# Layer 1's neighbour gather in two row tiles by image, and the last residual adds of layer 3 on VectorE

## The chip, the cores and the metric

One core of a Trainium2 chip runs the whole kernel. The metric is the device time of one execution in microseconds; the median of three runs is given.

## The reference

Four layers work one after the other on x of shape (8, 128, 64, 64), each as x = x + layer(group_norm(x)). Layer 0 is a deformable attention, layer 2 a sum of depthwise convolutions with a 1x1 mix, layer 3 four recurrent sweeps over rows and columns. The change touches layers 1 and 3. Layer 1 takes, for each pixel, the 3x3 neighbours (reflected at the border), weighs the most similar of them and adds the weighted sum to a group norm of the pixel; a small FFN follows:

```python
sim = jnp.einsum('bcp,bckp->bkp', cn, pn)
...
wts = jnp.exp(top_sim) * mask
wts = wts / jnp.sum(wts, axis=1, keepdims=True)
pat_sorted = jnp.take_along_axis(patches, order[:, None, :, :], axis=2)
out = jnp.einsum('bckp,bkp->bcp', pat_sorted, wts).reshape(B, C, H, W)
enhanced = out + _group_norm(x, gn_weight, gn_bias)
h = jax.nn.relu(jnp.einsum('oi,bihw->bohw', w1, enhanced) + b1[None, :, None, None])
ffn = jnp.einsum('oi,bihw->bohw', w2, h) + b2[None, :, None, None]
return enhanced + ffn
```

Layer 3's last sweep goes leftward over the columns, and its result gets the residual x added before it is stored.

## The kernel before

All times are those of float32 work. A matmul in float32 is run as two passes, so the profile counts each twice; transposes are one pass.

**Layer 1** (`layer1`, L1026) holds two images at a time, one in partitions 0 to 63 and one in 64 to 127 once they are transposed (a partition is then a column x of an image, the free axis rows and channels). A pass t of its main loop prepares pair t (t = 0 to 3) and gathers pair t-1 (t = 1 to 4) side by side; a pass has eight steps c, each a block of eight image rows. This text calls these passes stages. Between two stages `weights` (L1650) on VectorE turns dot products into the neighbours' weights `wsrc`, and four DMAs shift them by a partition (L1348, L1349).

Preparing block c: `norm` on ScalarE (L1498), `turn` on PE (transposes, L1424) with `copy_turned` on ScalarE (L1510), `shift` on SP (eight DMAs, L1287 to L1290), then products on GpSimd (`prod_up`, `prod_right`), VectorE (`side_prods`) and ScalarE (`square`, L1533), and their sums on VectorE (L1640, L1644). The products and sums of a block are made one step later.

Gathering block c: for each of its eight rows, `build` multiplies the mask `diag` (128x9x128) with a row's weights into `wdiag`, nine 128x128 matrices, of which four rows fit (`SLOTS`); rows 0, 2, 3, 5, 6 are built on VectorE (L1593), rows 1, 4, 7 on GpSimd (L1364). PE (`gather`, L1438) multiplies the staged rows `stage` (a copy by VectorE, L1600) with them: 72 matmuls of 128 columns in full 128-row form, in which half of each matrix is zero, since a matrix holds the blocks of both images. `gn_affine` on ScalarE (L1542) makes scale * x + shift from the residual block `xres` at the end of the step; `enhance` on VectorE (L1610) adds it to the gathered rows in PSUM a step later. The FFN of block c-1 (`hidden` L1447, `relu` L1518, `down` L1453, `copy_ffn` L1526) runs in step c between the gathers. `result` on GpSimd (L1384, L1386) adds `enh` and `xres` of block c-2, and SP stores it.

Each engine runs its list in order and waits on semaphores. SP's list in a step is `load_block`, `load_res`, `shift`, `store` of block c-2. `xres` has two slots, so a load waits for the result of two blocks before:

```python
def load_res(t, c, u):
    g = (t - 1) * STEPS + c
    wait(sp, res_ready, (g - 1) * 2)
    apart(sp, c)
    sp.dma_start(xres[:, u, :, :], image(x_in, t - 1, c)).then_inc(res_loaded[u], 16)
```

PE's list in a step is gather of rows 0 and 1, `hidden(c-1, 0)`, `turn(c)`, gather 2 and 3, `down(c-1, 0)`, `hidden(c-1, 1)`, gather 4 and 5, `down(c-1, 1)`, gather 6 and 7.

**Layer 3** (`layer3`, L2150) holds all eight images in `state` and runs two halves of four images in turn; half 0 leads by `LEAD` = 5 steps, so half 1 runs its last five steps alone. The right half of the columns gets its residual from GpSimd during the sweep (L2296). The left half of images 0 to 3 gets it from GpSimd when half 0 is through (L2302), that of images 4 to 7 from VectorE at the very end (L2367). ScalarE's queue loads the residuals into four slots as they come free (L2287), SP stores each image in two parts (L2224).

Of the kernel before, what the change touches and what calls it, by code (L numbers as in the profile page):

```python
# [1025 lines left out]
def layer1(nc, sh, x_in, w, out):  # L1026
# [11 lines left out]
    SLOTS = 4  # L1038
    BY_DVE, BY_POOL = (0, 2, 3, 5, 6), (1, 4, 7)
    ROUND = float(3 << 22)  # L1040
    with ExitStack() as ctx:
# [20 lines left out]
        wsrc = mem.sbuf("wsrc", [C, K2, H])  # L1062
        edge = mem.sbuf("edge", [C, 4])
        diag = mem.sbuf("diag", [C, K2, C])
        wdiag = mem.sbuf("wdiag", [C, SLOTS, K2, C])
        stage = mem.sbuf("stage", [C, 2, ROWS + 2, C])
        xres = mem.sbuf("xres", [C, 2, 2, CHUNK])
        affine = mem.sbuf("affine", [C, 2, CHUNK])
# [15 lines left out]
        with ExitStack() as sctx:  # L1084
# [32 lines left out]
            def _(pool):  # L1117
# [4 lines left out]
                pool.memset(wsrc[:, :, :], 0.0)  # L1122
# [6 lines left out]
                for b in range(2):  # L1129

                    for k in range(K2):
                        part = diag[64 * b:64 * b + 64, k, 64 * b:64 * b + 64]
                        chain.link(pool.affine_select(out=part, in_=part, compare_op=ALU.not_equal, fill=1.0, base=-(k % 3 - 1),
                                                      pattern=[[-1, W]], channel_multiplier=1))
# [60 lines left out]
        gather_ps = [[mem.psum(f"gather_ps{u}{half}") for half in range(2)] for u in range(2)]  # L1195
# [24 lines left out]
        diag_dve = mem.sem("diag_dve")  # L1220
        diag_pool = mem.sem("diag_pool")
        row_done = mem.sem("row_done")
        affine_ready = mem.sem("affine_ready")
# [15 lines left out]
        def rows_of(t, r, n):  # L1239

            return xt[:, t % 2, bass.ds(r, n), :]

# [28 lines left out]
        def _(sp):  # L1271
# [32 lines left out]
            for t in range(PAIRS + 1):  # L1304
# [10 lines left out]
                if t < PAIRS:  # L1315
# [28 lines left out]
                    by_dx = lambda ap, dx: ap.rearrange("p (e d) y -> p e d y", d=3)[:, :, dx, :]  # L1344
                    for b in range(2):
                        p = 64 * b
                        lo, hi = slice(p, p + 63), slice(p + 1, p + 64)
                        sp.dma_start(by_dx(wsrc[hi, :, :], 2), by_dx(sim[lo, :, :], 2)).then_inc(weights_shifted, 16)  # L1348
                        sp.dma_start(by_dx(wsrc[lo, :, :], 0), by_dx(sim[hi, :, :], 0)).then_inc(weights_shifted, 16)  # L1349
# [6 lines left out]
        def _(pool):  # L1356
            def build(t, c, *rows):
                g = (t - 1) * STEPS + c
                pool.wait_ge(weights_shifted, WS * t)
                for y in rows:  # L1360

                    wait(pool, row_done, g * ROWS + (y + 1 - SLOTS))
                    apart(pool, c)
                    pool.tensor_tensor(wdiag[:, y % SLOTS, :, :], diag[:, :, :],  # L1364
                                      wsrc[:, :, bass.ds(c * ROWS + y, 1)].to_broadcast([C, K2, C]), ALU.mult).then_inc(diag_pool, 1)

# [21 lines left out]
            for t in range(PAIRS + 1):  # L1388
                def step(c, u):
                    if t >= 1:  # L1390
                        build(t, c, 1)
                    if second_before(t, c):
                        result(c + ((t - 1) * STEPS - 2), u, 0)
                    if t >= 1:
                        build(t, c, 4)
# [4 lines left out]
                    if t >= 1:  # L1400
                        build(t, c, 7)
# [10 lines left out]
        def _(pe):  # L1412
# [14 lines left out]
            def gather(t, c, u, rows):  # L1427
                g = (t - 1) * STEPS + c
                for y in rows:
                    if y == 0:  # L1430
                        pe.wait_ge(staged, g + 1)

                        wait(pe, enh_ready, (g - 1) * 2)
                    for ready, own in ((diag_dve, BY_DVE), (diag_pool, BY_POOL)):
                        if y in own:
                            pe.wait_ge(ready, g * len(own) + (own.index(y) + 1))
                    for k in range(K2):
                        last = pe.matmul(gather_ps[u][y // 4][:, y % 4 * C:(y % 4 + 1) * C], stage[:, u, y + k // 3, :],  # L1438
                                         wdiag[:, y % SLOTS, k, :], start=(k == 0), stop=(k == K2 - 1))
                    last.then_inc(row_done, 1)  # L1440

            def hidden(g, u, b):
                pe.wait_ge(enh_ready, g * 2 + 2)
# [12 lines left out]
            for t in range(PAIRS + 1):  # L1456
                def step(c, u):
                    before = t >= 1 and not (isinstance(c, int) and t == 1 and c == 0)
                    g = (t - 1) * STEPS - 1 + c
                    if t >= 1:  # L1460
                        gather(t, c, u, (0, 1))
# [4 lines left out]
                    if t >= 1:  # L1466
                        gather(t, c, u, (2, 3))
# [23 lines left out]
        def _(act):  # L1491
# [43 lines left out]
            def gn_affine(t, c, u):  # L1535
                g = (t - 1) * STEPS + c
                act.wait_ge(res_loaded[u], (g + (2 - u)) * 8)

                wait(act, enh_ready, g * 2)
                for b in range(2):  # L1540
                    n = 2 * (t - 1) + b
                    act.activation(affine[:, b, :], xres[:, u, b, :], ACT.Identity, scale=gscale[:, n:n + 1],  # L1542
                                   bias=gshift[:, n:n + 1]).then_inc(affine_ready, 1)

            for t in range(PAIRS + 1):
# [4 lines left out]
                def step(c, u):  # L1550
                    before = t >= 1 and not (isinstance(c, int) and t == 1 and c == 0)
                    g = (t - 1) * STEPS - 1 + c
                    if t < PAIRS:
# [12 lines left out]
                    if t >= 1:  # L1566
                        gn_affine(t, c, u)
# [10 lines left out]
            g = PAIRS * STEPS - 1  # L1578
            for b in range(2):
# [4 lines left out]
        def _(dve):  # L1584
# [3 lines left out]
            def build(t, c, *rows):  # L1588
                g = (t - 1) * STEPS + c
                for y in rows:  # L1590

                    wait(dve, row_done, g * ROWS + (y + 1 - SLOTS))
                    dve.tensor_tensor(wdiag[:, y % SLOTS, :, :], diag[:, :, :],  # L1593
                                      wsrc[:, :, bass.ds(c * ROWS + y, 1)].to_broadcast([C, K2, C]), ALU.mult).then_inc(diag_dve, 1)

            def put_stage(t, c, u):
                g = (t - 1) * STEPS + c

                wait(dve, row_done, (g - 1) * ROWS)
                dve.tensor_copy(stage[:, u, :, :], rows_of(t - 1, c * ROWS, ROWS + 2)).then_inc(staged, 1)  # L1600

            def enhance(g, u):
                for half in range(2):
                    dve.wait_ge(row_done, g * ROWS + 4 * (half + 1))
                    if half == 0:
                        dve.wait_ge(affine_ready, g * 2 + 2)

                        wait(dve, res_half, (g - 1) * 2)
                    part = lambda ap: ap.rearrange("c b (y x) -> c y b x", x=W)[:, 4 * half:4 * half + 4, :, :]
                    dve.tensor_tensor(part(enh[:, u, :, :]), gather_ps[u][half][:, :].rearrange("c (y b x) -> c y b x", b=2, x=W),  # L1610
                                      part(affine[:, :, :]), ALU.add).then_inc(enh_ready, 1)
# [38 lines left out]
            def weights(t):  # L1650
# [72 lines left out]
                if t:  # L1723

                    dve.wait_ge(diag_pool, t * STEPS * len(BY_POOL))
                    dve.wait_ge(diag_dve, t * STEPS * len(BY_DVE))
                dve.tensor_copy(by_dx(wsrc[:, :, :], 1), by_dx(sim[:, :, :], 1)).then_inc(weights_ready, 1)

            for t in range(PAIRS + 1):
                if t >= 1:  # L1730
                    dve.wait_ge(weights_shifted, WS * t)

                def step(c, u):
                    before = t >= 1 and not (isinstance(c, int) and t == 1 and c == 0)
# [689 lines left out]
```

## Time and profile before

| | us |
|---|---|
| median of 3 runs | 6434.84 |
| lowest, highest | 6428.44, 6439.73 |
| the profiled execution | 6428.9 |
| its span | 6426.9 |

The rest of the document reads this one execution. PE is the matmul engine and PEld its weight loads, DVE is VectorE, ACT ScalarE, POOL GpSimd, SP the engine that issues most DMAs (SPq: its queue). A row of the timeline has the start in us, the length in us, engine, line, operation, the tiles written and read, the shape, how many instructions it merges, and in brackets the idle time before and who ended it. A row of the windows view has the stretch, its length, the busy time of PE, PEld, DVE, ACT and POOL (with instruction counts), the granted TensorE clock as a share of full (1.00 is 2.4 GHz, 0.50 is 1.2 GHz), the busy share of the DMA engines and GB/s. Ends of matmuls are modelled: a pass's length holds a tail that overlaps the next pass.

### The profile page before, as it was taken

The page shows a single profiled execution, that of the slowest core. Times are in us where ns is not written, and L with a number is a line of the kernel's source. Part 1 is how long each engine was busy: PE and PEld are TensorE (multiplying, and loading weights), DVE is VectorE, ACT ScalarE, POOL GpSimd, SP SyncE. Part 2 cuts the span into 40 slices and gives each one's busy share as a digit, 9 for nine tenths or more (in the row PEclk, how much of TensorE's full clock was granted, in tenths as well). Part 3 has the DMA queues.
Part 4 walks back from the last instruction along what each step waited for, and adds up shares of the span by engine and source line. Part 5 has one row for each costly group of instructions (what it writes and reads, how often), then busy time and mean ns, then how long its engine had stood idle before and what let it go on. Part 6 is the DMA issues. An engine that isn't in the chain of part 4 may idle for free. (4 is left out here: it accounts for less than half of the span.)

```text
span 6426.9 us, 129253 instructions
## 1 busy us (share of the span) xinstructions
PE 5265.2 (82%) x49774; PEld 4307.3 (67%) x49774; DVE 4264.0 (66%) x7220; ACT 2377.9 (37%) x4272; POOL 2582.3 (40%) x1460
## 2 busy tenths in 40 slices
PE   2878787878787877156859587999979999999997
PEld 1656565656555555044647465777779999999997
DVE  5767677777676767567768658999833333455565
ACT  1666666656565665122323126665510000000000
POOL 1535454445354544245747457888800000000021
PEclk9989898888898988588979798999989999999998
DMA  3000000000000000222223110110140000000034
GB/s 134 15 28 15 28 28 15 28 28 17 27 21 22 27 17 16 85 69 67 91 71 100 40 63 15 50 47 37 36 150 0 0 0 0 0 0 0 0 52 131
DMA packets 215659, 252.28 MB, mean 39 GB/s; under 512 B 157216, under 2 KB 158496, under 8 KB 208032
## 3 DMA queue, kind: packets, MB, share of 16 engines
q1 hardware_dynamic: 83872, 229.30, 10.2%
q10 hardware_dynamic: 131328, 16.78, 1.7%
q8 instruction: 298, 4.88, 0.3%
q14 instruction: 161, 1.32, 0.1%
HBM read 139.49 MB, written 67.11 MB: 32 GB/s over the span
## 5 line engine op out<-in xcount | busy, mean ns | idle before, releaser
L2332 DVE SCALAR_TENSOR_TENSOR l_state<-l_conv,l_state 128x256 f32 x500 | 292.4, 585 | 794.7 <-PE l_conv L2257 794.7
L527 POOL TENSOR_TENSOR l_probs<-l_probs,l_inv 128x1024 f32<-128x1024 f32 x256 | 493.0, 1931 | 567.9 <-DVE l_inv L937 567.3
L1438 PE MATMUL l_gather_ps<-l_wdiag,l_stage 128*128 128x128 f32 x4608 | 546.9, 279 | 163.9 <-DVE l_wdiag L1593 163.8
L1438 PEld LDWEIGHTS l_gather_ps<-l_wdiag,l_stage 128*128 128x128 f32 x4608 | 536.9, 195 | 208.0 <-issue 150.1
L2257 PE MATMUL l_conv<-l_carry_hi,l_taps_hi 128*128 128x248 f32 (+2 forms) x4500 | 628.5, 284 | 38.3 <-DVE l_carry_hi L2317 38.3
L2296 POOL TENSOR_TENSOR l_state<-l_state,l_xres 128x2048 f32<-128x2048 f32 x8 | 37.1, 4670 | 1475.7 <-DVE l_carry_lo L2319 1475.7
L2257 PE MATMUL l_conv<-l_carry_lo,l_taps_hi 128*128 128x248 f32 (+2 forms) x4500 | 622.8, 283 | 7.4 <-DVE l_carry_lo L2319 7.4
L2257 PE MATMUL l_conv<-l_carry_hi,l_taps_lo 128*128 128x248 f32 (+2 forms) x4500 | 627.7, 285 | 0.0
L2257 PEld LDWEIGHTS l_conv<-l_carry_hi,l_taps_hi 128*128 128x128 f32 x4500 | 580.4, 191 | 41.8 <-DVE l_carry_hi L2317 41.7
L2109 DVE SCALAR_TENSOR_TENSOR l_acc<-l_xpad,l_w,l_acc 128x1024 f32<-128x1024 f32 x448 | 574.5, 1289 | 14.8 <-ACT l_acc L2010 1.3
L1929 POOL TENSOR_TENSOR l_sum<-l_sum,l_prod 128x1024 f32<-128x1024 f32 x224 | 538.9, 2406 | 111.0 <-ACT l_prod L2026 92.3
L2257 PEld LDWEIGHTS l_conv<-l_carry_lo,l_taps_hi 128*128 128x128 f32 x4500 | 576.0, 189 | 8.7 <-DVE l_carry_lo L2319 8.7
L2257 PEld LDWEIGHTS l_conv<-l_carry_hi,l_taps_lo 128*128 128x128 f32 x4500 | 581.2, 191 | 0.0
L606 PEld LDWEIGHTS l_upper<-l_rows_T,l_hats 128*64 128x64 f32 x16384 | 516.4, 142 | 86.5 <-issue 84.7
L606 PE MATMUL l_upper<-l_rows_T,l_hats 128*64 128x64 f32 x16384 | 551.7, 228 | 0.0
L773 ACT ACTIVATE l_probs<-l_probs,l_shift 128x256 f32<-128x256 f32 x1024 | 506.9, 496 | 103.0 <-DVE l_shift L922 101.4
L590 PE MATMUL l_lower<-l_hats,l_rpe 32*128 32x256 f32 x4096 | 315.4, 424 | 262.8 <-issue 119.9
L517 POOL TENSOR_TENSOR l_hats<-l_table,l_place 128x1024 f32<-128x1024 f32 x256 | 499.2, 1950 | 0.0
L513 POOL TENSOR_TENSOR l_hats<-l_table,l_place 128x256 f32<-128x256 f32 x256 | 180.9, 706 | 765.4 <-PE l_upper L606 393.1
L898 DVE TENSOR_SCALAR l_hats<-l_hats 128x1280 f32<-128x1280 f32 x256 | 373.6, 1460 | 169.0 <-ACT l_hats L751 169.0
L1364 POOL TENSOR_TENSOR l_wdiag<-l_diag,l_wsrc 128x1152 f32<-128x1152 f32 x96 | 249.9, 2603 | 464.3 <-DMA l_wsrc<-l_sim 239.7
L590 PEld LDWEIGHTS l_lower<-l_hats,l_rpe 32*128 32x128 f32 x4096 | 203.9, 196 | 309.8 <-issue 223.1
(293 smaller groups left out, 9856.7 us busy)
## 6 DMA issues: line engine op xcount, KB each, us to landing
l_xleft<-l_xt SPq DMA_DIRECT2D x64, 283.5 KB
l_xright<-l_xt SPq DMA_DIRECT2D x64, 283.5 KB
stat_xs<-in_x SPq DMA_DIRECT2D x8, 2048.0 KB, 23.1
l_hats<-in_x SPq DMA_DIRECT2D x8, 2048.0 KB, 7.7
l_xraw<-in_x SPq DMA_DIRECT2D x8, 2048.0 KB, 8.6
after_layer<-l_xraw SPq DMA_DIRECT2D x64, 256.0 KB, 2.0
l_xblk<-after_layer SPq DMA_DIRECT2D x32, 512.0 KB, 4.6
l_xres<-after_layer SPq DMA_DIRECT2D x32, 512.0 KB, 4.4
```

What stands on the lines that cost most here:

```text
L517: pool.tensor_tensor(xhat(ky).rearrange("c (n i) -> c n i", i=W), grid.rearrange("c (n i) -> c n i", n=1).to_broadcast([C, KW, W]), place[ ...
L527: pool.tensor_tensor(part, part, inv[:, u, cols].rearrange("c (j o) -> c j o", o=1).to_broadcast([C, 4, KEYS]), ALU.mult).then_inc(scaled_ ...
L590: last = pe.matmul(bank[r][:, h * YHAT:(h + 1) * YHAT], rpe[rows, ky // 2, GROUP_HEADS * g + h, :], yhat(ky)[rows, :], start=True, stop=True)
L606: last = pe.matmul(bank[4 + half][64 * s:64 * s + 64, n * UNITS:(n + 1) * UNITS], xhat(ky)[:, k * W:(k + 1) * W], rows_T[:, ky % 2, k, 64 ...
L773: act.activation(probs[:, u, m, :], probs[:, u, m, :], ACT.Exp, scale=-1.0, bias=shift[:, u, m:m + 1], accum_out=sums[:, u, m:m + 1]).then ...
L898: dve.tensor_scalar(slot, slot, 1.0, 0.0, ALU.subtract, ALU.min).then_inc(hats_ready, 1)
L1364: pool.tensor_tensor(wdiag[:, y % SLOTS, :, :], diag[:, :, :], wsrc[:, :, bass.ds(c * ROWS + y, 1)].to_broadcast([C, K2, C]), ALU.mult).th ...
L1438: last = pe.matmul(gather_ps[u][y // 4][:, y % 4 * C:(y % 4 + 1) * C], stage[:, u, y + k // 3, :], wdiag[:, y % SLOTS, k, :], start=(k == ...
L1929: pool.tensor_tensor(part33(blk), part33(blk), rows(prod33[:, j % PRODUCTS, :]), ALU.add).then_inc(added33, 1)
L2109: last = dve.scalar_tensor_tensor(acc, src, tap, acc, op0=ALU.mult, op1=ALU.add)
L2257: last = pe.matmul(conv[h][:, 0:HB * W].rearrange("c (b w) -> c b w", b=HB)[:, :, lo:lo + ncol], w[:, s, k, :], carry[:, h, :, at:at + nco ...
L2332: dve.scalar_tensor_tensor(row, conv[h][:, 0:HB * W].rearrange("c (b w) -> c b w", b=HB), 0.0, row, op0=ALU.max, op1=ALU.add).then_inc(lin ...
```

## The change

In layer 1 the gather is turned round. It goes by source rows s = 0 to 9 in place of target rows: a source row serves up to three target rows, so its matmul has 64, 128 or 192 columns. Each image has its own 64 partitions as contraction and its own PSUM bank. `diag` becomes 128x3x64, `wdiag` holds all ten sources of a block, and VectorE alone builds them. PE's new `affine` opens each bank with two matmuls of `xres` by a diagonal matrix of the group norm's scales (`gdiag`, made once per stage by `scales`); the shift comes as the bias of `enhance`, which moves to ScalarE, as does the stage copy. `wsrc` is kept by source row, through a second tile `wout`.

In layer 3 the left residual adds of images 0 to 3 move from GpSimd to VectorE, behind each of half 1's last five steps, in two parts per image.

```diff
-                for b in range(2):
...
-                    for k in range(K2):
+                    for k in range(3):
...
-            def gather(t, c, u, rows):
+            def affine(t, c, u):
                 g = (t - 1) * STEPS + c
+                pe.wait_ge(res_loaded[u], (g + (2 - u)) * 8)
+                if isinstance(c, int) and c == 0:
+                    pe.wait_ge(gdiag_ready, t)
+                wait(pe, enh_ready, (g - 1) * 2)
+                for b in range(2):
+                    pe.matmul(gather_ps[u][b][:, :], gdiag[:, b, :], xres[:, u, b, :], start=True, stop=False)
+            def gather(t, c, u, *sources):
+                g = (t - 1) * STEPS + c
+                for s in sources:
+                    if s == 0:
+                        pe.wait_ge(staged, g + 1)
+                    pe.wait_ge(diag_built, g * SOURCES + (s + 1))
+                    first, final = targets(s)
+                    for dx in range(3):
+                        for b in range(2):
+                            at = slice(64 * b, 64 * b + 64)
+                            last = pe.matmul(gather_ps[u][b][:, (s - 2 + first) * W:(s - 1 + final) * W], stage[at, u, s, :],
+                                             wdiag[at, s, dx, first:final + 1, :].rearrange("p j x -> p (j x)"), start=False,
+                                             stop=(s == SOURCES - 1 and dx == 2))
                     last.then_inc(row_done, 1)
...
                     if t >= 1:
-                        gather(t, c, u, (0, 1))
+                        affine(t, c, u)
+                        gather(t, c, u, 0, 1)
...
-                        gather(t, c, u, (2, 3))
+                        gather(t, c, u, 2, 3, 4)
...
-                        gather(t, c, u, (4, 5))
+                        gather(t, c, u, 5, 6)
...
-                        gather(t, c, u, (6, 7))
+                        gather(t, c, u, 7, 8, 9)
...
+            def put_stage(t, c, u):
...
+                wait(act, row_done, (g - 1) * SOURCES)
...
+                act.activation(stage[:, u, :, :], rows_of(t - 1, c * ROWS, SOURCES), ACT.Copy).then_inc(staged, 1)
+            def enhance(t, c, u):
...
+                act.wait_ge(row_done, (g + 1) * SOURCES)
+                wait(act, res_half, (g - 1) * 2)
+                for b in range(2):
...
+                    act.activation(enh[:, u, b, :], gather_ps[u][b][:, :], ACT.Identity, bias=gshift[:, n:n + 1]).then_inc(enh_ready, 1)
...
-            def build(t, c, *rows):
+            def build(t, c, *sources):
...
+                for s in sources:
+                    first, final = targets(s)
+                    n = final + 1 - first
+                    wait(dve, row_done, (g - 1) * SOURCES + (s + 1))
+                    dve.tensor_tensor(wdiag[:, s, :, first:final + 1, :],
...
+                                      .to_broadcast([C, 3, n, W]), ALU.mult).then_inc(diag_built, 1)
...
+                for e in range(3):
+                    last = dve.tensor_copy(wout[:, 2 - e, :, e:e + H], sim[:, 3 * e:3 * e + 3, :])
+                link(last)
+                dve.tensor_copy(wsrc[:, :, 1, :], wout[:, :, 1, :]).then_inc(weights_ready, 1)
...
+                if parts[0] == (1, 3, STEPS[3] - LEAD) and len(parts) == 1:
+                    dve.wait_ge(lo_ready[0], BEFORE[3] + STEPS[3] + 1)
+                    for q in range(LEAD):
+                        step(1, 3, STEPS[3] - LEAD + q)
+                        if q < HB:
+                            add_left(2 * q, 2 * q + 1)
+                    continue
```

In a step ScalarE's list now begins with `put_stage(c)` and `enhance(c-1)`, and `gn_affine` is gone from its end. VectorE's list is build 0, 1, 2, `side_prods(c-1)`, build 3, 4, `side_sums`, build 5, 6, the sums that wait for ScalarE's and GpSimd's products, build 7, 8, 9, `stats(c-2)`. GpSimd's is `result(c-2, 0)`, `result(c-2, 1)`, `prod_up(c-1)`, `prod_right(c-1)`. SP's list is unchanged, and so are the slots of `xres`.

## Rows read from the trace of the kernel before

**Rows 1.** Windows view, layer 1, stages t=2 and t=4 (columns: see above).

```profile
3061.00:3284.00 223.00, 198.44 (x1344) 161.90 (x1344) 184.30 (x138) 74.49 (x107) 169.96 (x72) 0.98 0.31 99
3628.00:3827.00 199.00, 193.93 (x1296) 158.30 (x1296) 108.59 (x85) 47.83 (x70) 113.99 (x62) 0.98 0.15 45
```

**Rows 2.** Timeline, VectorE, stage t=2: two stage copies; start, length, engine, line.

```profile
3144.53 0.80 DVE L1600 COPY l_stage<-l_xt 128x1280 f32 x1
3171.94 0.81 DVE L1600 COPY l_stage<-l_xt 128x1280 f32 x1
```

**Rows 3.** Timeline, PE: FFN and gather passes of t=4, transposes of t=2.

```profile
3707.53 1.88 PE L1447 MATMUL l_hid_ps<-l_enh,l_w1T 128*128 128x512 f32 x4
3709.25 4.18 PE L1438 MATMUL l_gather_ps<-l_wdiag,l_stage 128*128 128x128 f32 x36
3127.65 0.66 PE L1424 MATMUL l_turn_ps<-all_ident,l_xnorm 128*128 128x128 f32 x4 [0.87 <-ACT l_xt L1510]
```

**Rows 4.** Timeline, PE, layer 0: passes on 32-row tiles, and the passes before.

```profile
1001.58 1.13 PE L621 MATMUL l_lower<-l_keys,l_q 32*128 32x256 f32 x8
2483.82 1.16 PE L606 MATMUL l_upper<-l_rows_T,l_hats 128*64 128x64 f32 x34
2484.91 1.15 PE L590 MATMUL l_lower<-l_hats,l_rpe 32*128 32x256 f32 x16
```

**Rows 5.** One line's view and groups by line; then the timeline, VectorE, t=2.

```profile
L1593 DVE TENSOR_TENSOR l_wdiag<-l_diag,l_wsrc x160: 1342/1964/3286, 2786.7 to 3803.4; 128x1152 f32<-128x1152 f32 x160
L1685 DVE TENSOR_TENSOR l_sim<-l_sim,l_inv_avg 128x576 f32<-128x576 f32 x4 | 3.0, 759 | 0.1
L1533 ACT ACTIVATE l_prod<-l_xt x32: 1043/1047/1057, 2606.8 to 3564.0; 128x1024 f32 x22, 128x1024 f32<-128x1024 f32 x10
3137.57 3.47 DVE L1640 TENSOR_REDUCE l_dots<-l_prod 128x1024 f32 x3 [3.62 <-ACT l_prod L1533]
```

**Rows 6.** Timeline of t=2, one line's view of L1384, and landing of L1297.

```profile
3128.15 2.27 POOL L1386 TENSOR_TENSOR l_res<-l_res,l_xres 128x512 f32<-128x512 f32 x1
3130.65 0.39 SPq L1297 DMA_DIRECT2D l_xres<-after_layer  x1
3139.61 1.88 PE L1453 MATMUL l_ffn_ps<-l_hid,l_w2T 128*128 128x512 f32 x4
3142.16 2.39 POOL L1384 TENSOR_TENSOR l_res<-l_res,l_enh 128x512 f32<-128x512 f32 x1
L1384 POOL TENSOR_TENSOR l_res<-l_res,l_enh x64: 1256/2246/2395, 2831.7 to 3827.6; 128x512 f32<-128x512 f32 x64
DMA to landing us min/median/max: 3.6/4.4/5.4
```

**Rows 7.** Timeline, PE, three waits; windows view behind two and in layer 0.

```profile
3143.47 4.76 PE L1438 MATMUL l_gather_ps<-l_wdiag,l_stage 128*128 128x128 f32 x38 [1.98 <-DVE l_wdiag L1593]
3907.84 2.07 PE L1976 MATMUL l_mix<-l_sum,l_w3T 128*128 128x512 f32 x2 [5.42 <-DVE l_lo L2139]
6365.32 2.27 PE L2257 MATMUL l_conv<-l_carry_hi,l_taps_hi 128*128 128x256 f32 x9 [3.84 <-DVE l_carry_hi L2317]
3907.80:3913.80 6.00, 5.96 (x12) 4.06 (x13) 3.71 (x3) 6.00 (x6) 3.97 (x2) 0.50 0.01 3
6365.30:6376.00 10.70, 7.77 (x33) 7.21 (x34) 8.02 (x4) 0.00 (x0) 10.70 (x3) 0.50 1.05 328
346.00:360.00 14.00, 14.00 (x60) 8.77 (x60) 7.67 (x37) 9.21 (x34) 6.72 (x4) 0.50 0.04 16
```

**Rows 8.** Timeline, VectorE, start and end of stage t=2 of layer 1.

```profile
3061.28 0.83 DVE L1600 COPY l_stage<-l_xt 128x1280 f32<-128x1280 f32 x1 [4.78 <-DMA l_wsrc<-l_sim]
3292.75 0.19 DVE L1654 COPY l_dots<-l_dots 128x63 f32<-128x63 f32 x1
```

**Rows 9.** Timeline, setup of layer 1: the matmul behind the selects.

```profile
2577.43 0.58 PE L1151 MATMUL l1s_ps<-l1s_mn,l_res 128*128 128x16 f32 x2 [5.03 <-POOLq L1139]
```

**Rows 10.** Windows view, the end of the kernel.

```profile
6395.00:6427.00 32.00, 0.00 (x0) 0.00 (x0) 9.90 (x9) 0.00 (x0) 0.00 (x0) 0.50 1.09 336
```

More of the change, by code:

```diff
@@ L1194, in layer1 @@
         turn_ps = [mem.psum("turn_ps")]
[L1195 removed]
+        gather_ps = [[mem.psum(f"gather_ps{u}{b}") for b in range(2)] for u in range(2)]
         hid_ps = [mem.psum(f"hid_ps{h}") for h in range(2)]
@@ L1425, in turn @@
                     last.then_inc(turned, 1)
-            def gather(t, c, u, rows):
+            def affine(t, c, u):
                 g = (t - 1) * STEPS + c
-                for y in rows:
-                    if y == 0:
-                        pe.wait_ge(staged, g + 1)
[L1433 to L1439, printed above, removed]
+                pe.wait_ge(res_loaded[u], (g + (2 - u)) * 8)
[8 more added lines that the diff above has]
+                    if s == 0:
+                        pe.wait_ge(staged, g + 1)
+                    pe.wait_ge(diag_built, g * SOURCES + (s + 1))
[6 more added lines that the diff above has]
+                                             stop=(s == SOURCES - 1 and dx == 2))
                     last.then_inc(row_done, 1)
             def hidden(g, u, b):
-                pe.wait_ge(enh_ready, g * 2 + 2)
+                pe.wait_ge(enh_ready, g * 2 + (b + 1))
                 for h in range(2):
@@ L1586, in _, with scales @@
             link = chain.link
-            def build(t, c, *rows):
+            def build(t, c, *sources):
                 g = (t - 1) * STEPS + c
[L1590 to L1611, printed above, removed]
+                for s in sources:
[3 more added lines that the diff above has]
+                    dve.tensor_tensor(wdiag[:, s, :, first:final + 1, :],
+                                      diag[:, :, :].rearrange("p d (o x) -> p d o x", o=1).to_broadcast([C, 3, n, W]),
+                                      wsrc[:, first:final + 1, :, bass.ds(c * ROWS + s, 1)].rearrange("p j d o -> p d j o")
+                                      .to_broadcast([C, 3, n, W]), ALU.mult).then_inc(diag_built, 1)
+            def scales(t):
+                wait(dve, row_done, (t - 1) * STEPS * SOURCES)
+                for b in range(2):
+                    n = 2 * (t - 1) + b
+                    last = dve.tensor_scalar(gdiag[:, b, :], sh.ident[:, :], gscale[:, n:n + 1], None, ALU.mult)
+                last.then_inc(gdiag_ready, 1)
             def stats(t, c, u):
@@ L2296, in _ @@
                 pool.tensor_tensor(half, half, xres[:, b % SLOTS, :, :], ALU.add).then_inc(right_added, 1)
-            for b in range(HB):
-                pool.wait_ge(lo_ready[0], BEFORE[3] + STEPS[3] + 1)
-                pool.wait_ge(res_loaded[b % SLOTS], 16 * ((B + b) // SLOTS + 1))
-                half = state[:, b, :, 0:MID]
-                pool.tensor_tensor(half, half, xres[:, b % SLOTS, :, :], ALU.add).then_inc(left_added[0], 1)
         @block.vector
```

106 lines of the change are left out of this document (43 added, 63 removed).

## The prediction

> **What bounds the kernel now.** I read the busy windows by stage first. Layer 1 holds nearly the whole change: four stages (t = 1 to 4) gather pair t-1, eight blocks each; in t = 1 to 3 the next pair is prepared beside it. PE is busy 89% of stage t=2 and 97% of t=4, at the upper level of its clock but for each stage's start [rows 1]. The distance from one stage copy to the next gives the period of a block in t=2: 27.41 us [rows 2]. In t=4 PE's work alone makes it: 144 gather passes of 128 columns, 4.18 us for 36 with a 0.17 us tail, so 0.111 each, are 16.0; 16 passes of 512 columns at 0.43 (1.88 us for four with the tail) are 6.9; together 22.9 [rows 3]. In t=2 the transposes and waits for VectorE's diagonals come on top.
>
> **Gather matmuls.** Columns per block stay 9,216 (24 target rows x 3 dx x 2 images x 64, against 8 x 9 x 128), but each matmul uses 64 rows, so two can run side by side. Rows for that: eight 256-column passes on two 32-row tiles of layer 0 took 1.13 us, a step of 0.108; sixteen on four tiles took 1.15, a step of 0.052 [rows 4]. Alone such a pass needs 0.213 (256 of the 0.43 per 512). Two tiles thus halve the time, four quarter it. I take 3 n x 0.111 us for a source with n targets, but n=2's price for n=1, where weight loads set the pace: 1.3 us for sources 0-1, 3.0 for 2-4, 2.0 for 5-6, 2.3 for 7-9. That is 8.6 for 16.0. If the tiles didn't overlap it would be 16.0; I take overlap, since the 64-row pairs alternate as those passes do. The Trainium skill, "Trainium Kernel Development and Optimization", Best Practices, says always to tile to 128 partitions. By that rule 64-row matmuls waste half the array and the sum below would be +172 us, by the rows it is +50; the trace speaks against the rule, for layer 0's small tiles overlap.
>
> **Affine on PE.** Four passes of 512 columns: 1.72 us more per block. It replaces two ScalarE operations.
>
> **Mode changes.** Between 64-row and full tiles there are eight per block. Where layer 0 goes from L606 to L590, the last L606 pass ends about as the first L590 pass starts [rows 4]: a drain of about 0.15 us plus an unhidden weight load, 0.2 together; bounds 0 and 0.4. That is 1.6 us of each block.
>
> **VectorE and GpSimd.** A build shrinks from 1,152 elements to 192, 384 or 576; 576 with a broadcast operand take 0.76 us [rows 5], so a block's ten take at most 6.4 us (0.34 and 0.55 for the shorter, by length). They replace five of 1.96 on VectorE [rows 5], where two enhances and the stage copy go too. VectorE falls well under the period, GpSimd loses its three builds. ScalarE gains the stage copy (about 1.3, by length from its 1.05 us square [rows 5]) and two enhances, each of half the square's length, loses two affines; it has room. PE stops bounding by its work: it would need about 22.8 us in t=1 to 3 (18.2 to the last FFN matmul, then until 20.3 for build 7, held behind the three reductions that wait for ScalarE's square [rows 5], then 2.3 and a change) and 18.8 in t=4.
>
> **The new wait.** Before, the residual block xres was read late (affine at the end of a step). Now affine opens the bank, so all gathers of block c queue on PE behind load_res(c). That load overwrites the slot of block c-2, so it waits for GpSimd's result(c-2), that for copy_ffn, that for down(c-2, 1), which PE runs late in step c-1. The ring, from affine's start: affine 1.72, sources 0-1 1.3, hidden 1.72, transposes 2.1 (eight passes of 0.111, the 0.87 wait for ScalarE's copy between them [rows 3], tails), sources 2-4 3.0, down and hidden 3.44, sources 5-6 2.0, down 1.72, six mode changes 1.2: 18.2 us (16.1 in t=4). Then: GpSimd starts 0.83 after the FFN matmuls (3139.61 + 1.72, then 3142.16) [rows 6]. Its two adds take 1.26 each alone and about 2.25 beside VectorE's two-input work [rows 6]; then VectorE is in its reductions or builds for about half of that, so 3.5 (ends 2.5 and 4.5), 3.3 in t=4. SP issues 0.23 after the add's end (3130.42 to 3130.65), and the load lands after 3.6 to 5.4 us [rows 6]; I take 3.7, for the shift DMAs are over by then; 0.1 to PE. That is 8.4 and 8.2: **26.6 us** in t=1 to 3, **24.3 us** in t=4. Behind the waiting affine stands all of PE; PE is idle for some 3.8 and 5.5 us each step.
>
> **The clock.** In stage t=2 a wait of 2 us in each step (1.98 at 3143.47 [rows 7]) left PE at full level. After a wait of 5.42 us in layer 2 PE ran six us at 0.50, and after one of 3.84 us in layer 3 it was at 0.50 for 10.7 us, with waits between [rows 7]. So t=4's gap loses about 3 us a step (half of six). t=1 to 3's gap lies next to the 3.8 us row: I take 2.5, between 0 and 3. More is possible: a stretch of mixed tiles in layer 0 stayed at 0.50 for 14 us though PE was busy throughout [rows 7], a loss of 7. Steps: **29.1** and **27.3 us**.
>
> **The sum by stages.** In t=2, before: 231.5 us from the landed weights (3061.28) to the first copy of the next weights (3292.75) [rows 8]. After: 3.5 (load_res, issued behind the weight shifts and load_block), a first step of 26.6 + 3.0, six of 29.1, 33.5 from the last step's start until the last reduction (builds until 21.3, stats 1.3, side products 3.9, six reductions 7.0), 0.9 for three more small copies: 242. So +10.5, likewise in t=3. In t=1 the first two steps carry little FFN and neither side waits much there; its six full steps at 29.1 for 27.41 are +10, its setting out and end -2: +8. In t=4 seven steps at 27.3 for 22.9 are +31; its start, where VectorE's first long builds and the slow first gathers of before go, takes some 6 back: +25.
>
> **Setup.** Twelve of 18 selects and most of a 1,152-element memset go, a memset is added; PE waited 5.03 us for that chain [rows 9]. Ends -5 and 0; I take -4, since two thirds of the chain's selects go.
>
> **Layer 3.** From the first store, near 6365, the DMA engines are full: a busy share of 1.05 at 328 GB/s in the first 10.7 us [rows 7], 1.09 at 336 GB/s in the last 32 [rows 10]; 16 stores and four residual loads remain. Taking the adds off GpSimd lets the last five steps end earlier, but the first store (first VectorE add after the first of these steps, about 6365) isn't earlier and the bytes are the same: 0, ends -3 and +3.
>
> Sum: 8 + 10.5 + 10.5 + 25 - 4 = +50 us. On the profiled execution's own 6428.9 us (its span is 6426.9) that is 6479; the median of three, 6434.84, lies 5.9 above it, and on it the forecast is **6485 us**. About 0.2% (13 us) is what a measurement of this kernel can tell from none.
>
> **Rivals.** (1) *The clock holds* over the 3.8 us gaps. It decides at a loss of about 0.5 us per step in t=1 to 3: below it, the whole is not slower by 0.2%. With none, the four stages and the setup give -7, -4.5, -4.5, +25 and -4: 6440, no change. For it: 2 us waits cost nothing; against: the 3.84 us wait [rows 7]. If besides the adds run alone (2.5) and t=4 keeps its clock, steps are 25.6 and 23.5: 6393, faster. (2) *The load isn't last*: were it landed before PE is through, steps would be 22.8 and 18.8, -31 a stage: 6307. It needs the 8.4 us after the FFN to shrink to 4.4; the landing alone takes 3.6. (3) *The row tiles don't overlap.* Sources 0 to 6 grow by 6 us, steps to 32.7 and 31.9: 6607. Against it stand [rows 4]. (4) *The low clock lasts*: a loss of 7 per step gives about 6615; mixed tiles in layer 0 speak for it [rows 7], the full-array work after each wait against.
>
> **Numbers.** Forecast 0.48, (1) without change 0.17, (1) faster 0.15, (2) 0.08, (3) 0.07, (4) 0.05. Slower: 0.48 + 0.07 + 0.05 = 0.60; same 0.17; faster 0.23. The range goes from 6393, which leaves out (2), to 6575, which leaves out (3) and most of (4); the forecast's own is 6455 to 6530.
>
> **What would show it.** Right: PE idle once per step just before the new affine matmuls, ended by the DMA into xres; gather pairs at half the column time; the clock at 0.50 behind these waits; periods near 29 and 27 us; GpSimd's second result add just before each load. Wrong: no wait on xres at affine (the ring is misread), gather passes at 0.16 us per 192 columns without overlap, or PE's last wait ended by a VectorE build.

## The result and the profile after

| | us |
|---|---|
| before, median of 4 runs (lowest, highest) | 6433.57 (6428.44, 6439.73) |
| after, median of 4 runs (lowest, highest) | 6512.49 (6505.29, 6516.82) |
| after / before, 95% interval | 1.0121 (1.0104 to 1.0139) |
| the profiled execution of after, its span | 6509.91, 6508.2 |

The changed kernel is 79 us slower; 50 were predicted, in a range from 6393 to 6575 us. The spans differ by 81.3 us. VectorE's first copy of `weights` (L1654 before, L1659 after) and the ends of the layers cut this into parts:

| part | before | after | measured | predicted |
|---|---|---|---|---|
| layer 0 and setup, to the first transposes of layer 1 | 2586.04 | 2578.56 | -7.5, of which layer 0 -2.6 | -4 |
| t=0, to the first `weights` | 148.2 | 148.6 | +0.4 | 0 |
| t=1 | 275.3 | 291.0 | +15.7 | +8 |
| t=2 | 283.2 | 303.7 | +20.5 | +10.5 |
| t=3 | 283.5 | 303.9 | +20.4 | +10.5 |
| t=4, to the start of the last result add | 252.8 | 278.7 | +25.9 | +25 |
| layers 2 and 3 | | | +5.9 | 0 |

First the windows of stages t=2 and t=4 of after, which answer to [rows 1]: PE does less work (1184 and 1136 instructions for 1344 and 1296), but its busy time is the same in t=2 (199.2 us for 198.4) and only 8% less in t=4, for the granted clock is 0.81 and 0.87 where it was 0.98.

```profile
3074.00:3312.00 238.00, 199.18 (x1184) 126.67 (x1184) 153.87 (x149) 78.72 (x112) 81.96 (x46) 0.81 0.28 89
3681.00:3902.00 221.00, 178.42 (x1136) 109.30 (x1136) 71.42 (x95) 54.63 (x76) 45.84 (x34) 0.87 0.12 37
```

PE's waits in six steps of each of these stages (us in total, times, longest) differ in kind:

```profile
PE l_gather_ps L1435 <- DVE l_wdiag L1605: 21.3, 13, 2.7
PE l_turn_ps L1411 <- ACT l_xt L1509: 5.2, 6, 0.9
...
PE l_gather_ps L1423 <- DMA l_xres<-after_layer: 35.5, 6, 6.0
```

In t=4 it is the forecast wait, once per step, for the load into `xres`. In t=2 PE waits for builds instead. One step of t=4 in the timeline shows the ring whole:

```profile
3754.73 1.02 PE L1451 MATMUL l_ffn_ps<-l_hid,l_w2T 128*128 128x512 f32 x2
3755.68 2.53 PE L1435 MATMUL l_gather_ps<-l_wdiag,l_stage 64*128 64x192 f32 x36
3756.55 1.28 POOL L1377 TENSOR_TENSOR l_res<-l_res,l_enh 128x512 f32<-128x512 f32 x1 [3.03 <-ACT l_res L1525]
3757.91 1.66 POOL L1379 TENSOR_TENSOR l_res<-l_res,l_xres 128x512 f32<-128x512 f32 x1
3759.82 0.39 SPq L1301 DMA_DIRECT2D l_xres<-after_layer  x1
3763.99 3.78 PE L1423 MATMUL l_gather_ps<-l_xres,l_gdiag 128*128 128x512 f32 x4 [5.78 <-DMA l_xres<-after_layer]
```

From the end of the last FFN matmul (3755.7) to affine (3763.99) are 8.3 us; 8.2 were predicted. The adds take 3.0 us (3.3 predicted) and SP issues 0.25 later. The landing takes 4.0 to 4.6 us in t=4 and 3.5 to 3.7 in t=2 (the line's view of L1301, first for the loads of t=4, then for those of t=2), where 3.7 was forecast for both; the shorter adds and the longer landing of t=4 cancel.

```profile
DMA to landing us min/median/max: 4.0/4.2/4.6
DMA to landing us min/median/max: 3.5/3.7/3.7
```

A step of t=2 has the same chain on GpSimd and SP, but beside it VectorE is late:

```profile
3151.20 3.47 DVE L1645 TENSOR_REDUCE l_dots<-l_prod 128x1024 f32 x3 [6.81 <-ACT l_prod L1532]
3151.47 1.98 PE L1451 MATMUL l_ffn_ps<-l_hid,l_w2T 128*128 128x512 f32 x4
3154.59 5.51 DVE L1605 TENSOR_TENSOR l_wdiag<-l_diag,l_wsrc 128x576 f32<-128x576 f32 x3
3155.60 1.66 POOL L1379 TENSOR_TENSOR l_res<-l_res,l_xres 128x512 f32<-128x512 f32 x1
3156.19 3.20 PE L1435 MATMUL l_gather_ps<-l_wdiag,l_stage 64*128 64x192 f32 x24 [2.74 <-DVE l_wdiag L1605]
3157.22 2.66 POOL L1366 TENSOR_TENSOR l_prod<-l_xt 128x1024 f32 x1
3157.84 0.38 SPq L1301 DMA_DIRECT2D l_xres<-after_layer  x1
3160.16 1.55 PE L1435 MATMUL l_gather_ps<-l_wdiag,l_stage 64*128 64x64 f32 x12 [0.77 <-DVE l_wdiag L1605]
3161.63 3.78 PE L1423 MATMUL l_gather_ps<-l_xres,l_gdiag 128*128 128x512 f32 x4
```

Builds 7 to 9 take 5.51 us, priced at 1.65 (0.76, 0.55 and 0.34), PE waits 2.74 us for the first, and the last gather ends at 3161.7, when the load of 3157.84 lands too. So two chains end at one moment. The four affine passes then take 3.78 us, where the same row takes 1.98 at the full clock (filler run below), because the clock is down; the windows view of three stretches, from the gather behind the wait on:

```profile
3156.19:3161.63 5.44, 4.67 (x36) 3.79 (x37) 5.44 (x5) 0.00 (x0) 5.44 (x3) 0.57 0.41 127
3161.63:3170.60 8.97, 8.97 (x33) 4.99 (x32) 8.97 (x11) 2.95 (x5) 0.68 (x1) 0.50 0.00 0
3170.60:3186.80 16.20, 12.68 (x82) 7.86 (x80) 6.30 (x8) 7.10 (x10) 4.32 (x4) 1.00 0.43 139
```

The steps (mean of a stage's last six, from one block's first affine matmul to the next) are 29.7 us in t=2 (3103.15 to 3281.09) and 27.5 in t=4 (3708.33 to 3873.28); predicted were 29.1 and 27.3. But 29.7 is a mean of two lengths. Four of the six steps of t=2 take 30.6 to 30.9 us and two take 27.5 and 27.6, behind the same waits for builds; the windows of one of each, affine to affine, differ in the granted clock:

```profile
3161.63:3192.32 30.69, 26.32 (x150) 16.62 (x148) 20.79 (x21) 10.05 (x14) 10.52 (x7) 0.78 0.28 91
3192.32:3219.78 27.46, 23.09 (x151) 15.06 (x149) 20.79 (x21) 10.01 (x14) 10.52 (x7) 0.87 0.32 100
```

The stage's end stretches more. From the last affine of t=2 (3281.09) to the first copy of `weights` are 40.8 us, not 33.5; VectorE's rows there, which answer to [rows 8], with builds 7 to 9 starting 23.7 us behind affine in place of 19.6 and lasting 5.8:

```profile
3304.74 5.79 DVE L1605 TENSOR_TENSOR l_wdiag<-l_diag,l_wsrc 128x576 f32<-128x576 f32 x3
...
3316.12 5.71 DVE L1645 TENSOR_REDUCE l_dots<-l_prod 128x8 f32<-128x1024 f32 x5
3321.86 0.19 DVE L1659 COPY l_dots<-l_dots 128x63 f32<-128x63 f32 x1
```

The setup row answers to [rows 9]: the wait for GpSimd's selects is gone.

```profile
2570.03 0.58 PE L1152 MATMUL l1s_ps<-l1s_mn,l_res 128*128 128x16 f32 x2 [0.18 <-POOLq L1140]
```

The end of the kernel, answering to [rows 10], is again a stretch of full DMA engines:

```profile
6476.00:6508.00 32.00, 0.00 (x0) 0.00 (x0) 7.08 (x6) 0.00 (x0) 0.00 (x0) 0.50 1.01 316
```

### The profile page after: what moved, and what is told of

Its sections match the earlier page's. It is cut to its first block and busy times, and to the rows that moved or that the text cites. A ratio compares the mean times of both kernels' runs of the same rounds, so it can differ in the third digit from the quotient of the medians.

```text
span 6508.2 us, 127971 instructions
## 1 busy us (share of the span) xinstructions
PE 5238.1 (80%) x49134; PEld 4143.9 (64%) x49134; DVE 4158.6 (64%) x7312; ACT 2407.4 (37%) x4304; POOL 2248.4 (35%) x1349
## 5 line engine op out<-in xcount | busy, mean ns | idle before, releaser
L2327 DVE SCALAR_TENSOR_TENSOR l_state<-l_conv,l_state 128x256 f32 (+1 forms) x500 | 292.1, 584 | 789.0 <-PE l_conv L2258 789.0
L1435 PEld LDWEIGHTS l_gather_ps<-l_wdiag,l_stage 64*128 64x128 f32 x3840 | 326.7, 221 | 193.0 <-DVE l_wdiag L1605 108.3
L1435 PE MATMUL l_gather_ps<-l_wdiag,l_stage 64*128 64x192 f32 (+2 forms) x3840 | 372.7, 350 | 76.2 <-DVE l_wdiag L1605 76.1
L922 DVE CUSTOM_DVE_ANT_0 l_probs<-l_lower,l_bias 128x256 f32<-128x256 f32 x1024 | 369.9, 418 | 59.1 <-PE l_lower L621 45.3
L1605 DVE TENSOR_TENSOR l_wdiag<-l_diag,l_wsrc 128x576 f32<-128x576 f32 (+2 forms) x320 | 314.1, 1024 | 138.1 <-PE l_gather_ps L1435 138.1
## 6 DMA issues: line engine op xcount, KB each, us to landing
l_xleft<-l_xt SPq DMA_DIRECT2D x64, 283.5 KB
l_xright<-l_xt SPq DMA_DIRECT2D x64, 283.5 KB
```

The costliest lines, as they stand in the source:

```text
L922: last = dve.tensor_tensor_reduce(probs[:, u, m, :], bank[m // 2][:, (m % 2) * KEYS:(m % 2 + 1) * KEYS], bias[:, unit(o, m), :], 1.0, 3.0e ...
L1435: last = pe.matmul(gather_ps[u][b][:, (s - 2 + first) * W:(s - 1 + final) * W], stage[at, u, s, :], wdiag[at, s, dx, first:final + 1, :].r ...
L1605: dve.tensor_tensor(wdiag[:, s, :, first:final + 1, :], diag[:, :, :].rearrange("p d (o x) -> p d o x", o=1).to_broadcast([C, 3, n, W]), w ...
```

## The experiments

Two theories stood after this. The *ring* (the load of `xres` behind GpSimd's result) sets the step in every stage; or in t=1 to 3 *VectorE* does, whose builds 7 to 9 stand behind reductions that wait for ScalarE's square, which waits for the FFN's relu. All kernels below start from the changed one. Steps are measured as above:

| kernel | time, us | step t=1 | t=2 | t=3 | t=4 |
|---|---|---|---|---|---|
| changed | 6512.5 | 28.7 | 29.7 | 29.7 | 27.5 |
| load ahead | 6429.2 | 29.2 | 29.7 | 29.4 | 18.65 |
| builds early | 6460.0 | 27.7 | 27.3 | 27.7 | 27.5 |
| both | 6297.6 | 22.6 | 24.0 | 23.4 | 18.65 |
| one more add | 6557.7 | 30.7 | 30.7 | 30.8 | 30.3 |
| filler in t=4 | 6494.8 | 29.7 | 30.1 | 29.7 | 24.7 |
| few products | 6501.7 | 28.3 | 30.1 | 29.6 | 27.2 |
| filler in t=1 to 3 | 6447.0 | 26.5 | 26.1 | 26.1 | 27.1 |

**The load for affine ahead of the ring.** The second tile lies over tiles that only `weights` uses. SP issues this load first in each step; GpSimd's `result` now waits for `xres` itself.

```diff
+            def load_aff(t, c, u):
...
+                wait(sp, row_done, (g - 2) * SOURCES + 1)
...
+                sp.dma_start(xaff[:, u, :, :], image(x_in, t - 1, c)).then_inc(aff_loaded[u], 16)
...
-                    pe.matmul(gather_ps[u][b][:, :], gdiag[:, b, :], xres[:, u, b, :], start=True, stop=False)
+                    pe.matmul(gather_ps[u][b][:, :], gdiag[:, b, :], xaff[:, u, b, :], start=True, stop=False)
```

> The changed kernel, but affine reads its own copy of the residual block (a second tile, loaded by a DMA of its own that waits only for the gather of two blocks before), so the block's start no longer waits for the load behind GpSimd's result. Theory (the ring sets the step; in t=1 to 3 builds 7 to 9 end at the same moment as the load, as a second limit): t=4 steps fall from 27.5 to about 19.5 us (16.0 to the last FFN matmul, 2.5 for sources 7 to 9, 1 for the rest), the stage by some 60 us; in t=1 to 3 builds 7 to 9 still end where they do, so these steps keep 28 to 29.5 us; in all 6440 to 6460 us. Rival A (the ring is the only limit in t=1 to 3 too): those steps fall to about 24 us, in all near 6340 us. Rival B (the wait is not this ring): 6510 us as the changed kernel.

Measured: 6429.18 us (ten runs), 0.9995 of before (0.9985 to 1.0004). That is the theory's account, 11 us beyond its range on the fast side. In t=4 PE's timeline has no wait left, and a step is the 18.65 us of its work:

```profile
3727.86 2.53 PE L1447 MATMUL l_gather_ps<-l_wdiag,l_stage 64*128 64x192 f32 x36
3730.32 1.98 PE L1435 MATMUL l_gather_ps<-l_xaff,l_gdiag 128*128 128x512 f32 x4
3732.24 1.61 PE L1447 MATMUL l_gather_ps<-l_wdiag,l_stage 64*128 64x64 f32 x24
3733.78 1.99 PE L1457 MATMUL l_hid_ps<-l_enh,l_w1T 128*128 128x512 f32 x4
3735.69 3.19 PE L1447 MATMUL l_gather_ps<-l_wdiag,l_stage 64*128 64x192 f32 x36
3738.82 1.98 PE L1463 MATMUL l_ffn_ps<-l_hid,l_w2T 128*128 128x512 f32 x4
```

36 passes of 192 columns take 3.13 us from start to start, 0.087 each, where one of 128 columns in full form took 0.111 [rows 3]: the two row tiles do overlap. In t=2, without the ring, the step stays, and so does PE's wait for builds:

```profile
PE l_gather_ps L1447 <- DVE l_wdiag L1617: 16.8, 9, 2.7
```

**Builds 7 to 9 early.**

```diff
-                        build(t, c, 5, 6)
+                        build(t, c, 5, 6, 7, 8, 9)
                     if lagging:
                         pool_sums(t, c - 1)
-                    if t >= 1:
-                        build(t, c, 7, 8, 9)
```

> The changed kernel with builds 7 to 9 ahead of the three reductions that wait for ScalarE's square; the ring stands. Theory (two limits that end together): PE no longer waits 2.7 us for build 7 but idles before affine, as it does in t=4; steps of t=1 to 3 stay within 1.5 us of 29.5; in all 6470 to 6515 us. Rival C (builds 7 to 9 alone set the step in t=1 to 3): steps fall by 5 us or more, in all below 6430 us.

Measured: 6460.03 us, ratio 1.0044 (1.0027 to 1.0060); 10 us below the theory's range and well short of the rival, at steps of 27.3 to 27.7 us. The wait moves to affine, as the theory had it, for 5 us in each step of t=2; but the clock is now 0.94 there, not 0.81, which the theory had not. Waits and windows of t=2, the latter of 150 us and of two stretches behind one wait:

```profile
PE l_gather_ps L1423 <- DMA l_xres<-after_layer: 25.1, 5, 5.1
```

```profile
3100.00:3250.00 150.00, 119.75 (x824) 75.55 (x822) 107.19 (x103) 55.65 (x78) 53.15 (x32) 0.94 0.32 103
...
3148.40:3151.50 3.10, 3.06 (x4) 1.18 (x4) 3.10 (x3) 0.00 (x0) 0.93 (x1) 0.50 0.00 0
3151.60:3170.60 19.00, 18.13 (x145) 12.35 (x144) 12.38 (x16) 7.39 (x10) 4.08 (x4) 1.00 0.37 117
```

**Both.** The two edits together.

> Both edits together: residual block for affine loaded ahead, and builds 7 to 9 ahead of the reductions. Theory (two limits): only now do the steps of t=1 to 3 get shorter, to 22 to 25 us at the full clock (PE has 18.2 us to the last FFN matmul and 2.5 for sources 7 to 9), t=4 as with the first edit alone; in all 6280 to 6350 us, more than the two edits' gains added up. Rivals A and C: no less than the one edit that works alone, near 6340 or 6380 us, with the other edit worth nothing.

Measured: 6297.59 us, ratio 0.979 (0.9773 to 0.9806). The edits give 83 and 52 us alone and 215 together: two limits that end together, as the theory has it. What is left in t=2 is a wait for the new load, which SP issues behind the shift DMAs:

```profile
PE l_gather_ps L1435 <- DMA l_xaff<-after_layer: 10.9, 5, 2.8
```

**One more add in the ring.**

```diff
                     pool.wait_ge(ffn_copied, g * 2 + (b + 1))
+                    pool.tensor_tensor(spare[:, :], res[:, u, b, :], enh[:, u, b, :], ALU.add).then_inc(spared, 1)
+                    pool.wait_ge(spared, g * 2 + (b + 1))
```

> The changed kernel with one more add of 128x512 per image on GpSimd in result (its sum goes to a spare tile nobody reads), so that the residual load is issued later by the add of the second image, 1.27 us alone. Theory (the load of xres ends the wait in t=4): t=4 steps grow by 1.3 us, the stage by 9 to 11 us. In t=1 to 3, if the ring binds there too, steps grow by 1.3 to 2 us, in all 6545 to 6565 us; if only builds 7 to 9 bind there, those stages stay within 3 us, in all near 6522 us.

Measured: 6557.7 us, one run, in the range for a ring that binds in every stage. The mean steps of t=1, 2 and 3 grow by 2.0, 1.0 and 1.1 us. In t=2 both kinds of step grow, the shorter (now 29.2 to 29.4) by 1.7 and the longer (31.9 to 32.2) by 1.3, as forecast; the mean grows less because there are now three of each. PE now waits for the load in each of the six steps of t=2 (first line below), which it did not before, so the ring binds there as well. In t=4 the steps grow by 2.8, not 1.3 (second line): the waits are up to 7.7 us where they were up to 6.0, and the clock is 0.79 for 0.85; the total owes part of its fit to that.

```profile
PE l_gather_ps L1427 <- DMA l_xres<-after_layer: 14.1, 6, 2.9
PE l_gather_ps L1427 <- DMA l_xres<-after_layer: 45.2, 6, 7.7
```

**Filler in the wait of t=4.**

```diff
-                pe.wait_ge(res_loaded[u], (g + (2 - u)) * 8)
...
+                if t == PAIRS:
+                    for q in range(6):
+                        pe.matmul(gather_ps[u][q % 2][:, :], gdiag[:, q % 2, :], xres[:, 1 - u, q % 2, :], start=True, stop=True)
+                pe.wait_ge(res_loaded[u], (g + (2 - u)) * 8)
```

> The changed kernel with six more matmuls of 512 columns (twelve passes, 5.2 us at the full level) before affine in every step of t=4; they read the residual block of the step before and write a bank that affine then opens anew, so they only fill PE's wait for the load of some 5.9 us. Theory (the wait drops the clock, and the low level costs each step of t=4 about 3 us): the granted clock stays near 1.00 in t=4, steps fall from 27.5 to 24 to 25 us, the stage by 20 to 28 us, in all 6484 to 6494 us. Rival D (the ring's own terms make 27.5 us and the clock costs nothing): steps stay within 1 us of 27.5 or grow, in all 6505 to 6520 us.

Measured: 6494.83 us, ratio 1.0098 (1.0082 to 1.0113). The clock is 1.00 and the step 24.7 us, in the theory's range; the total is 1 us above its upper end (t=1 and t=2 came out longer in the traced run). Windows of t=4, then PE's rows at one wait:

```profile
3700.00:3860.00 160.00, 156.18 (x989) 92.96 (x988) 62.03 (x79) 44.48 (x61) 38.31 (x28) 1.00 0.13 40
```

```profile
3733.36 5.42 PE L1423 MATMUL l_gather_ps<-l_xres,l_gdiag 128*128 128x512 f32 x12
3739.39 1.98 PE L1426 MATMUL l_gather_ps<-l_xres,l_gdiag 128*128 128x512 f32 x4 [0.61 <-DMA l_xres<-after_layer]
```

The ring without the clock's part is thus 24.7 us; the forecast had 24.3, and 3 for the clock, which is 27.5 - 24.7 = 2.8.

**GpSimd's products cut.**

```diff
-                pool.tensor_tensor(prod[2][:, :, :], x, up, ALU.mult).then_inc(pool_prods, 1)
+                pool.tensor_tensor(prod[2][:, 0:1, :], x[:, 0:1, :], up[:, 0:1, :], ALU.mult).then_inc(pool_prods, 1)
...
```

> The changed kernel with GpSimd's two products of each block cut to one of eight rows; the reductions of VectorE over them read the square in their place, so VectorE's list and all waits stay (seven eighths of two of the five dot products are left out). Theory (builds 7 to 9 take 5.5 us in place of 2.3 because GpSimd's two-input work runs beside them): with only result's second add beside them they take 3 to 3.5 us, PE gets sources 7 to 9 some 2 us sooner, and what is left is the ring: steps of t=1 to 3 at 27 to 28.5 us as in the run with builds ahead, in all 6455 to 6485 us; t=4, which has no products, as in the changed kernel. Rival G (the builds are slow by their own broadcast reads): builds 7 to 9 stay at 5 us or more, steps at 29 to 30 us, in all 6500 to 6515 us.

Measured: 6501.7 us, one run: the theory's time was missed and the rival's met, but by its mechanism the rival fails. (The 2.3 us in the text above is PE's time for sources 7 to 9; the builds had been priced at 1.65.) The builds shrink nearly as the theory said, so GpSimd's work beside them did make them long; the time did not follow. VectorE's row and PE's next affine:

```profile
3183.62 3.62 DVE L1605 TENSOR_TENSOR l_wdiag<-l_diag,l_wsrc 128x576 f32<-128x576 f32 x3
...
3190.32 3.78 PE L1423 MATMUL l_gather_ps<-l_xres,l_gdiag 128*128 128x512 f32 x4 [0.72 <-DMA l_xres<-after_layer]
```

Now the load ends last, by 0.72 us, PE still waits 2.74 us for build 7, and the clock in t=2 is 0.80. So the length of the builds is not what makes 29.7 us of 27.3. That left the clock, which falls behind the wait for build 7.

**Filler in the waits of t=1 to 3.**

```diff
+            def fill(u, n):
+                for q in range(n):
+                    pe.matmul(gather_ps[1 - u][q % 2][:, :], gdiag[:, q % 2, :], enh[:, 1 - u, q % 2, :], start=True, stop=True)
...
-                        gather(t, c, u, 7, 8, 9)
+                        for s, n in ((7, 3), (8, 1), (9, 1)):
+                            if before and t < PAIRS:
+                                fill(u, n)
+                            gather(t, c, u, s)
```

> The changed kernel with matmuls that only fill PE's waits in t=1 to 3: three of 512 columns (six passes, 2.6 us at the full level) ahead of source 7, where PE waits 2.7 us for the build, and one each ahead of sources 8 and 9; they write the bank of the block before, which has been read out. Builds, ring and all other waits stay. Theory (after the run with few products: the short waits around builds 7 to 9 keep the clock low far into the next step, and that, not the builds' length, makes 29.7 us of the 27.5 of the run with builds ahead): the granted clock of t=2 rises from 0.82 to over 0.93, steps fall to 26.5 to 28 us, in all 6440 to 6475 us. Rival H (builds 7 to 9 and GpSimd's part of the ring make the step at any clock): steps stay at 29 us or more, in all 6500 to 6520 us.

Measured: 6446.99 us (ten runs), ratio 1.0022 (1.0012 to 1.0032), 65 us faster than the changed kernel with more work on PE. The clock is 1.00 throughout t=2:

```profile
3110.00:3260.00 150.00, 143.08 (x918) 85.22 (x916) 119.33 (x116) 57.11 (x81) 58.27 (x33) 1.00 0.32 101
```

The builds are as long as before (5.52 us at 3160.45, with GpSimd's adds beside them), and yet the step is 26.1 us:

```profile
3159.15 2.74 PE L1427 MATMUL l_gather_ps<-l_enh,l_gdiag 128*128 128x512 f32 x6
3162.06 1.25 PE L1439 MATMUL l_gather_ps<-l_wdiag,l_stage 64*128 64x192 f32 x12 [0.17 <-DVE l_wdiag L1612]
...
3166.22 0.89 PE L1439 MATMUL l_gather_ps<-l_wdiag,l_stage 64*128 64x64 f32 x12
3167.03 1.98 PE L1423 MATMUL l_gather_ps<-l_xres,l_gdiag 128*128 128x512 f32 x4
```

The residual load was issued at 3163.35; 3.7 us later it lands, as the last gather ends. Ring and builds meet at full clock too, and 3.5 us of the mean step are the clock: 1.4 of the shorter kind and 4.6 of the longer.

**Layer 3, and sooner loads.** Three kernels go on from the run with both edits: the left adds ahead of the last five steps, layer 3 as before the change, and the adds ahead with `load_aff` for the next block issued ahead of `load_res` and the shifts.

```diff
-                        step(1, 3, STEPS[3] - LEAD + q)
                         if q < HB:
                             add_left(2 * q, 2 * q + 1)
+                        step(1, 3, STEPS[3] - LEAD + q)
```

> The run with both edits (6297.6 us) and, in layer 3, VectorE's left adds ahead of each of the last five steps in place of behind it. Theory (the tail is a train of stores and residual loads whose start sets its end): the first add ends about 1.2 us after half 0's last step, the train starts 3 to 5 us sooner than with the adds behind and some 3 us sooner than with GpSimd's 4.6 us adds of before; the end moves with it: 5 to 9 us off, 6288 to 6293 us. Rival E (the bytes alone set the end): 6294 to 6301 us.

> The run with both edits, with layer 3 as it was before the change (left adds of images 0 to 3 on GpSimd). Theory (the layer 3 part of the change costs the 6 us by which its tail is longer in the trace): 5 to 7 us off, 6290 to 6293 us, and from the first store to the end some 62 us for 64. Rival E: within 2 us of 6297.6.

> As the run with both edits and the left adds ahead, and the load for affine is issued a step sooner, ahead of the eight shift DMAs of the block before and not behind them (SP's loop is written out for that). Theory (in t=1 to 3 PE still waits about 2 us a step for that load, 10.9 us over five steps): these waits go, the steps of t=1 to 3 fall from 22.6 to 24.0 us to 21 to 22.5, in all 6245 to 6265 us. Rival F (VectorE's chain of ScalarE's square, reductions and builds beside GpSimd's products is as long as PE's step): the wait only moves to a build, in all 6275 to 6292 us.

Measured: 6291.23 us (0.9783, 0.9769 to 0.9796), 6292.60 us (0.9785, 0.9772 to 0.9799) and 6271.45 us (0.9749, 0.9734 to 0.9763). The first two lie in their ranges, but that shows nothing of layer 3: both intervals overlap that of both edits alone, and in the traces, which are 14 and 12 us shorter, the difference lies in layer 1 (t=2 took 257.1 us, then 248.2 and 246.7; its granted clock was 0.93, then 0.99 and 1.00). From the first addition of the sweeps to the end, layer 3 lasts 1698.9 us before and 1704.6 after, but other runs of the changed code take 1699.6 to 1704.8, and the old code beside both edits took 1702.8. The 5.7 us of layer 3 are within that scatter.

The third has steps of 21.5 to 21.8 us in t=1 to 3, and its time lies between the two forecasts. The load's wait is gone and the clock is 1.00; what is left, by this trace, is VectorE, busy 113.5 of 120 us, and short waits for builds:

```profile
PE l_gather_ps L1450 <- DVE l_wdiag L1620: 5.7, 5, 1.1
PE l_turn_ps L1426 <- ACT l_xt L1524: 4.3, 5, 0.9
```

```profile
3060.00:3180.00 120.00, 110.00 (x818) 71.56 (x817) 113.52 (x108) 55.56 (x77) 69.39 (x35) 1.00 0.48 151
```

It beats both kernels, the one before by 2.5%: the row tiles pay once the residual block for affine comes in time and the builds are not last.

## Why the prediction was right, and where its sizes were off

- *Row tiles, affine, mode changes*: right. They and the FFN make 18.65 us of PE in t=4 where 18.8 were forecast, for 22.9 before. The line that the prediction quotes from the Trainium skill ("Trainium Kernel Development and Optimization", Best Practices), always to tile to 128 partitions, gives tensors in SBUF and PSUM as its reason. Read as a rule for the rows of a matmul, as the prediction reads it, it does not hold for this gather: by rival (3) a step of t=4 would have been 31.9 us, and it is 27.5.
- *The ring*: right. At full clock it gives 26.1 and 24.7 us; 26.6 and 24.3 were forecast. In t=4 the 8.2 us behind the FFN came out at 8.3 because two misses cancel, the adds 0.3 shorter and the landing 0.4 longer. Rival (2), that the load is not last, is right in t=1 to 3 only in so far as the builds end with it: the prediction's own sign for "wrong", a last wait ended by a build, is what the trace shows there, but one more add lengthens the step all the same.
- *Builds and VectorE*: mis-sized. "A block's ten take at most 6.4 us" priced a build alone; builds 7 to 9 of t=2 took 5.5 to 5.8 us for 1.65. The price was in [rows 5]: the old build has 1342 ns as its least and 1964 as its median, and GpSimd's adds were already priced at two values in [rows 6]. The Trainium skill ("GPSIMD Engine Reference", Specifications) says that GpSimd shares its SBUF interfaces with VectorE, with contention when the VectorE instruction has two SBUF inputs; the trace agrees, 5.51 us beside GpSimd's full work and 3.62 beside less of it. In mid-stage this cost little by itself (few products); at a stage's end it is 4.1 of the 7.3 us that were missing.
- *The clock*: the mechanism was right, the size in t=4 too (2.8 for 3). In t=1 to 3 it is 29.66 - 26.13 = 3.5 for 2.5 (t=2), because another wait than the one foreseen pulls it down: 2.74 us for build 7, in the midst of the step, then sparse gathers. That the mean step came so near 29.1 is partly luck. The stage's end has 4.1 us of it too: the last FFN matmul of t=2 ends 22.5 us behind affine, where 18.2 were forecast, and the builds behind it start as late (0.9 us came back in the work after them). In the filler run, at full clock, that end takes 36.5 us for 40.8.
- *The sum*: with 10.5 forecast for t=2, six steps give 6 x (29.7 - 29.1) = 3.4 more and the end 7.3; the first steps give 0.7 back: 20.5. In t=1 the steps are shorter than forecast (28.7), but its end takes 40.7 us as well: 15.7 for 8. Rival (1) priced a held clock in t=1 to 3 at 6440 us; the filler run, which holds it, took 6447.
- *Setup and layer 3*: -4.9 for -4; 0 within the scatter.

## What to carry to other kernels

When an operand moves from the end of a step to its start, follow the buffer it comes from through every engine that must free it, and give it a slot or a load of its own. Before shortening a step, list all the chains that end at its last instant: here either edit alone gave 52 to 83 us and both gave 215. And price an instruction from rows with the neighbour it will have, not from the row where it ran alone.

## What the runs showed of the hardware that was not expected

- A shorter wait can cost more clock than a longer one. Behind 5.12 us of idleness followed by dense work, PE was at 0.50 for about three microseconds; behind 2.74 us followed by gathers with waits between them, it was at or near 0.50 until 3170.6, some 13 us. A wait of 1.98 us followed by dense work had cost nothing [rows 7].
- The same wait before the same work does not always cost the same clock. In t=2 the low level lasted some 13 us behind build 7 in four of six steps and some 7 us in the other two (1.00 from 3195.3 on), which makes steps of 30.7 and 27.5 us. In t=4 it lasted some 4 us behind a wait of 5.78 us and nearly 9 behind one of 5.87, with steps of 26.6 and 28.7. What decides it, no run here shows.
- Matmuls whose result nobody reads made the kernel faster: 65 us in t=1 to 3 and 18 in t=4, by holding the clock through waits.
- The same code of layer 3 took from 1699.6 to 1704.8 us from run to run, so a change of a few microseconds there can't be read from one trace.
